# Three parts of 22, 45 and 37 rounds, no reads of crossing rows, and eight steps placed tile by tile

## The edit

- The parts are 22, 45 and 37 rounds (28, 39 and 37 before). The count ahead of everything covers 352 columns (448 before). The count of part 1 runs in 18 rounds, from round 4, in units of 5 groups of 4 tiles, 40 tiles a round (26 rounds, from round 2, units of 3 groups, before).
- The scan chunks are 88 rows for part 0 and 90 for part 1 (112 and 78).
- The rows of crossing nodes are no longer read back with four indirect DMAs: what the scan left in `tail` is used, and only the write remains, earlier.
- The first 8 steps are picked, cast and scattered tile by tile; before it was the first step alone.
- The last 4 gathers of part 1 go behind the read of the last part's crossing rows.
- In the last stage ScalarE takes each square root one group later.

```diff
--- before.py
+++ after.py
@@ -23,6 +23,8 @@
     K = 4
     STEPS = -(-(ET + 1) // K)
     J = 4
+    SINGLE = 2 * J
     ROUNDS = STEPS // J
     COLS = STEPS * K
     assert ROUNDS * J == STEPS and (STEPS - 1) * K == ET and EREST <= P
@@ -30,7 +32,7 @@
     PH = 3
     LAST = PH - 1
-    PRS = [28, 39, 37]
+    PRS = [22, 45, 37]
     R = [n * J * K for n in PRS]
     BASE = [0, PRS[0], PRS[0] + PRS[1]]
     COL0 = [0, R[0], R[0] + R[1]]
@@ -49,21 +51,21 @@
     SQ = UQ - HQ
     CU = R[0] // (UQ * K)
     LQ = R[0] // K - CU * UQ
-    assert 0 < LQ <= UQ and CU % 2 == 0
+    assert 0 < LQ <= UQ
     UF = CU + 1
-    CQ = [0, 3, 2]
+    CQ = [0, 5, 2]
     CB = [0] + [R[ph] // (CQ[ph] * K) for ph in (1, 2)]
     CN = [0, UF, UF + CB[1]]
     CB0 = [0] + [BASE[ph] - CB[ph] // 2 for ph in (1, 2)]
     assert all(CB[ph] * CQ[ph] * K == R[ph] and CB[ph] % 2 == 0 for ph in (1, 2))
-    assert CB0[1] == 2 and CB0[2] > BASE[1]
-    CH = [112, 78]
+    assert CB0[1] >= SINGLE // J == 2 and CB0[2] > BASE[1]
+    CH = [88, 90]
     CP = [4, 2]
     NC = [R[a] // CH[a] for a in range(LAST)]
     SHARE = [2 * F // (CP[a] * J) for a in range(LAST)]
@@ -73,8 +75,8 @@
     assert SCAN1[0] <= BASE[2] and SCAN1[1] + 3 <= ROUNDS
     KB = [0, 2 * NC[0], 2 * NC[0] + 2 * NC[1]]
-    LR = [28, 39]
-    SR = [14, 13]
+    LR = [22, 45]
+    SR = [11, 15]
     PARTS = [44, 126, 126, 126, 126, 44]
     NP2 = len(PARTS)
@@ -87,12 +89,15 @@
     SO_UP = [sum(p[1] for p in pieces[k % 2:k + 1:2]) for k in range(len(pieces))]
-    FIXR, FIXW = BASE[2] + 5, BASE[2] + 10
+    FIXW = BASE[2] + 6
     NPAIR = NT // 2
     PG = 7
     assert 2 * NPAIR == NT and NPAIR % PG == 0
+    GLATE = 4
     G = 4
@@ -201,7 +206,7 @@
         nfT = sb("nfT", [2 * F, P], f32)
         chain = sb("chain", [2 * F, P + 1], f32)
         carry = sb("carry", [P, 2, 2 * F], f32)
-        fixg = sb("fixg", [P, 2, 2 * F], f32)
+        fixg = sb("fixg", [P, 2 * F], f32)
         fixo = sb("fixo", [P, 2, 2 * F], f32)
         xn = sb("xn", [P, NT, D], f32)
         hp = [sb("h0", [P, NT * 2 * F], f32)[:].rearrange("p (t f) -> p t f", t=NT),
@@ -250,7 +255,7 @@
         iotak = iotap.bitcast(bf16).rearrange("p (n k) -> p n k", k=K)
         pM = [banks[:, 6, 256:258 + CX], banks[:, 6, 384:386 + CX]]
         assert 2 + CX <= 128
-        pO = [banks[:, 1, 0:NT], banks[:, 7, P:P + NT]]
+        pO = [banks[:, 1 + b, 0:NT] for b in range(2)]
         pN = banks[:, 7, 0:NT]
         pX = banks[:, 7, :].rearrange("p (k n) -> p k n", k=4)
         pF = banks[:, 4:8, :]
@@ -511,20 +516,12 @@
                     for j in range(J):
                         scatter(i, j, ph)
-            def pair_fix_read(a):
+            def pair_fix_write(a):
                 g.wait_ge(s_so[0], 16 * SO_UP[KB[a + 1] - 2])
                 g.wait_ge(s_so[1], 16 * SO_UP[KB[a + 1] - 1])
                 g.wait_ge(s_init, 16 * (1 + 2 * LAST + 3))
-                for d in range(2):
-                    g.wait_ge(s_fi, 2 * a + d + 1)
-                    if a:
-                        g.wait_ge(s_fo, a)
-                    g.indirect_dma_start(fixg[:, d, :], None, half_dram[a],
-                                         bass.IndirectOffsetOnAxis(fixi[:, 2 * a + d:2 * a + d + 1], 0)).then_inc(s_fg, 16)
-            def pair_fix_write(a):
                 g.wait_ge(s_fo, a + 1)
                 for d in range(2):
                     g.indirect_dma_start(half_dram[a], bass.IndirectOffsetOnAxis(fixi[:, 2 * a + d:2 * a + d + 1], 0),
@@ -535,23 +532,20 @@
                     g.indirect_dma_start(hp[a][:, 2 * m:2 * m + 2, :].rearrange("p t f -> p (t f)"), None, pair_dram[a],
                                          bass.IndirectOffsetOnAxis(pairi[:, a, m:m + 1], 0)).then_inc(s_hp[a][m // PG], 16)
-            g.wait_ge(s_feat[0], 16)
-            g.wait_ge(s_id, 1)
-            for k in range(K):
-                g.wait_ge(s_pos0, k + 1)
-                g.nop(nofuse=True)
-                g.indirect_dma_start(rows_dram[0], bass.IndirectOffsetOnAxis(pos[:, 0, k:k + 1], 0),
-                                     feat[:, 0, k, :], None).then_inc(s_scat[0], 16)
-            for j in range(1, J):
-                scatter(0, j, 0)
-            rounds(1, BASE[1], 0)
+            for s in range(SINGLE):
+                i, j = divmod(s, J)
+                g.wait_ge(s_feat[j], 16 * (i + 1))
+                g.wait_ge(s_id, s + 1)
+                for k in range(K):
+                    g.wait_ge(s_pos0, K * s + k + 1)
+                    g.nop(nofuse=True)
+                    g.indirect_dma_start(rows_dram[0], bass.IndirectOffsetOnAxis(pos[:, j, k:k + 1], 0),
+                                         feat[:, j, k, :], None).then_inc(s_scat[j], 16)
+            rounds(SINGLE // J, BASE[1], 0)
             rounds(BASE[1], BASE[2], 1)
-            rounds(BASE[2], FIXR, 2)
-            pair_fix_read(0)
-            rounds(FIXR, FIXW, 2)
+            rounds(BASE[2], FIXW, 2)
             pair_fix_write(0)
             rounds(FIXW, ROUNDS - 1, 2)
-            pair_fix_read(1)
             for j in range(J - 1):
                 scatter(ROUNDS - 1, j, LAST)
             scatter(ROUNDS - 1, J - 1, LAST, 1, EREST)
@@ -562,12 +556,13 @@
             pair_fix_write(1)
             pair_gathers(0, NPAIR - PG, NPAIR)
             g.wait_ge(s_fw, 64)
-            pair_gathers(1, 0, NPAIR)
+            pair_gathers(1, 0, NPAIR - GLATE)
             g.wait_ge(s_so[0], 16 * SO_UP[KB[LAST] + NP2 - 2])
             g.wait_ge(s_so[1], 16 * SO_UP[KB[LAST] + NP2 - 1])
             g.wait_ge(s_fi, 2 * LAST + 1)
-            g.indirect_dma_start(fixg[:, 0, :], None, scan_dram,
+            g.indirect_dma_start(fixg[:], None, scan_dram,
                                  bass.IndirectOffsetOnAxis(fixi[:, 2 * LAST:2 * LAST + 1], 0)).then_inc(s_fg, 16)
+            pair_gathers(1, NPAIR - GLATE, NPAIR)
             g.wait_ge(s_fs, 16)
             for t in range(NT):
                 g.indirect_dma_start(g1[:, t, :], None, scan_dram,
@@ -713,16 +708,21 @@
                 hots(oh_lo[:, j:j + 1, :, :], 0, P, K * s, 1)
                 hots(oh_hi[:, j:j + 1, :, :], 1, NT, K * s, 1).then_inc(s_oh, 1)
-            def first_tiles():
+            def single_tiles(s, j, i):
+                if i:
+                    v.wait_ge(s_scat[j], 16 * K * i)
                 for k in range(K):
-                    v.wait_ge(s_G0, k + 1)
+                    n = K * s + k
+                    v.wait_ge(s_G0, n + 1)
+                    if n >= 2 * K:
+                        v.wait_ge(s_pos0, n + 1 - 2 * K)
                     nc.vector.scalar_tensor_tensor(
-                        out=picked[:, k, :], in0=pO[k % 2], scalar=1.0, in1=oh_hi[:, 0, :, k],
-                        op0=ALU.mult, op1=ALU.mult, accum_out=posf[:, 0, k:k + 1]).then_inc(s_pick, 1)
-                    v.wait_ge(s_pick, k + 1)
-                    nc.vector.tensor_copy(pos[:, 0, k:k + 1], posf[:, 0, k:k + 1]).then_inc(s_pos0, 1)
-                v.wait_ge(s_pos0, K)
+                        out=picked[:, k, :], in0=pO[k % 2], scalar=1.0, in1=oh_hi[:, j, :, k],
+                        op0=ALU.mult, op1=ALU.mult, accum_out=posf[:, j % 2, k:k + 1]).then_inc(s_pick, 1)
+                    v.wait_ge(s_pick, n + 1)
+                    nc.vector.tensor_copy(pos[:, j, k:k + 1], posf[:, j % 2, k:k + 1]).then_inc(s_pos0, 1)
+                v.wait_ge(s_pos0, K * (s + 1))
                 v.sem_inc(s_pos, 1)
             def pick(s, j):
@@ -815,7 +815,7 @@
                         if last:
                             then(nc.vector.tensor_copy(tail[:, d, :], sc[:, b, 0 if d else n, :]))
-            def sort_round(i, first_round=False, last=False, count=None, scan=None, split=False):
+            def sort_round(i, first_round=False, last=False, count=None, scan=None, split=False, single=False):
                 for j in range(J):
@@ -831,8 +831,8 @@
                                    late_unit=ph == LAST)
                     if scan is not None:
                         scan_step(scan, J * (i - SCAN0[scan]) + j)
-                    if first_round and j == 0:
-                        first_tiles()
+                    if single:
+                        single_tiles(s, j, i)
                     else:
                         pick(s, j)
                         to_int(s, j, i)
@@ -898,12 +898,17 @@
                     crossing(ph, d)
             def change(ph):
-                v.wait_ge(s_fg, 16 * (2 * ph + 2 if ph < LAST else 2 * ph + 1))
+                if ph == LAST:
+                    v.wait_ge(s_fg, 16)
                 if ph:
                     v.wait_ge(s_fw, 32 * ph)
                 for d in range(2 if ph < LAST else 1):
-                    nc.vector.tensor_tensor(fixo[:, d, 0:F], fixg[:, d, 0:F], carry[:, d, 0:F], ALU.add)
-                    last = nc.vector.tensor_tensor(fixo[:, d, F:2 * F], fixg[:, d, F:2 * F], carry[:, d, F:2 * F], ALU.max)
```

(44 more changed lines are left out.)

## What the kernel has to compute

```
row = edge_index[0]                                   # src
seg_sum = segment_sum(edge_attr, row, N)              # edge_attr: [212500, 32]
seg_max = segment_max(edge_attr, row, N)              # 0 where a node has no edge
cnt = segment_sum(ones, row, N)
h = concatenate([seg_sum, seg_max, seg_sum / maximum(cnt, 1), u[0]], axis=1)
h = relu(h @ W1 + b1) @ W2 + b2                       # [97] -> 128 -> 64
out = layernorm(x + h)                                # [12500, 64]
```

## The kernel as it stood

| | |
|---|---|
| time, median of 3 runs | 2450.93 us |
| profiled execution: its own time / its span | 2454.57 us / 2452.8 us |
| busy over the span: GpSimd, TensorE, VectorE, ScalarE | 1803.0, 1794.0, 1534.3, 1232.6 us |
| scatters (L506), count, busy, idle ahead of them | 1657, 1597.9 us, 509.4 us of which 482.5 us "issue" |
| 190 to 400 us (part 0 placed, part 1 counted): busy GpSimd, TensorE, VectorE, ScalarE | 160.05, 163.13, 106.67, 102.66 us |
| 1700 to 1900 us (part 2 placed, part 1 scanned): the same | 151.86, 154.05, 137.59, 98.61 us |

### Profiler output for the unedited kernel

One profiled execution on the slowest core, in us unless ns is written; L12 is line 12 of the kernel. 1 busy time (PEld: TensorE's weight loads), 2 busy tenths in 40 slices (PEclk: granted clock), 3 DMA queues, 4 the chain that ended last, 5 costly groups with the idle time before them and its releaser, 6 DMA issues.

```text
span 2452.8 us, 50214 instructions
## 1 busy us (share of the span) xinstructions
PE 1794.0 (73%) x12453; PEld 1410.6 (58%) x12453; DVE 1534.3 (63%) x7769; ACT 1232.6 (50%) x3975; POOL 1803.0 (74%) x1890
## 2 busy tenths in 40 slices
PE   7887777887877777787777877777777777610198
PEld 6666666666655666665566655555666666510055
DVE  9555554444466666666665457666676767549677
ACT  8554444445444455445544435444454445427722
POOL 0777777777777777777777777777777777777775
PEclk8687777768687677767777658666566656665555
DMA  3111111111315434543443224454545554437522
GB/s 74 24 26 26 26 26 27 27 26 26 89 27 117 95 64 103 118 93 67 100 87 71 42 70 90 110 128 113 135 111 133 114 129 104 97 122 287 198 50 49
DMA packets 584591, 209.50 MB, mean 85 GB/s; under 512 B 541359, under 2 KB 571370, under 8 KB 583226
## 3 DMA queue, kind: packets, MB, share of 16 engines
q1 hardware_dynamic: 524794, 170.62, 29.3%
q0 software_dynamic: 59712, 38.10, 7.3%
HBM read 87.39 MB, written 121.17 MB: 85 GB/s over the span
## 4 chain that ended last, share of the span: by engine, by line
POOL 45%; issue 25%; PE 9%; DVE 9%; DMA 8%; ACT 2%; POOLq 1%; ACTq 0%; DVEq 0%; SPq 0%
POOL sorted_rows L506 41%; DMA sorted_rows<-feat,pos 5%; DVE sc L787 4%; POOL sc L573 4%; PE banks L1126 3%; DMA feat<-in_edge_attr 2%; PE banks L1119 2%; ACT table L1271 1%; DVE sc L621 1%; PE banks L1108 1%; PE banks L1106 1%; PE banks L1098 1%; DVE picked L734 1%; PE banks L1062 1%; POOLq L504 1%
## 5 line engine op out<-in xcount | busy, mean ns | idle before, releaser
L506 POOL DMA_INDIRECT sorted_rows<-feat,pos x1657 | 1597.9, 964 | 509.4 <-issue 482.5
L1126 PE MATMUL banks<-table,work 128*128 128x98 f32 x3328 | 952.0, 380 | 0.0
L1119 PE MATMUL banks<-work 128*128 128x98 bf16 x1664 | 447.7, 269 | 441.9 <-ACT table L1271 441.7
L734 DVE SCALAR_TENSOR_TENSOR picked<-banks,work 128x98 f32<-128x98 f32 x1660 | 330.7, 256 | 679.0 <-PE banks L1127 669.0
L1126 PEld LDWEIGHTS banks<-table,work 128*128 128x128 f32 x3328 | 731.2, 271 | 0.3
L1119 PEld LDWEIGHTS banks<-work 128*128 128x128 bf16 x1664 | 206.2, 124 | 666.3 <-ACT table L1271 660.8
L1271 ACT ACTIVATE table<-banks 128x98 f32<-128x98 f32 x1664 | 422.8, 254 | 158.7 <-PE banks L1119 148.8
L787 DVE TENSOR_TENSOR_SCAN sc<-banks,xs 128x79 f32<-128x79 f32 (+3 forms) x1920 | 488.9, 327 | 2.1
L1127 PE MATMUL banks<-work,earlier 128*128 128x98 bf16 x1664 | 450.5, 271 | 0.0
L1262 ACT ACTIVATE earlier<-banks 128x512 bf16<-128x512 f32 x416 | 248.4, 597 | 365.4 <-PE banks L1108 364.0
L1258 ACT ACTIVATE loT<-banks 128x512 bf16<-128x512 bf16 x416 | 246.2, 592 | 146.1 <-PE banks L1098 131.4
(11 more groups left out here) (169 smaller groups left out, 1484.6 us busy)
## 6 DMA issues: line engine op xcount, KB each, us to landing
scanned_pairs<-sc SPq DMA_DIRECT2D x96, 416.0 KB
scanned_pairs<-sc SPq DMA_DIRECT2D x64, 448.0 KB
sorted_rows<-feat,pos POOLq DMA_INDIRECT x1661
feat<-in_edge_attr SPq DMA_DIRECT2D x415, 64.0 KB
xs<-sorted_rows SPq DMA_DIRECT2D x32, 643.5 KB
scanned_rows<-sc SPq DMA_DIRECT2D x4, 4032.0 KB
xs<-sorted_rows SPq DMA_DIRECT2D x32, 462.0 KB
xs<-sorted_rows SPq DMA_DIRECT2D x4, 2079.0 KB
```

The lines of the kernel that those rows point to most:

```text
L506: g.indirect_dma_start(rows_dram[ph], bass.IndirectOffsetOnAxis(pos[0:parts, j, k:k + 1], 0), feat[0:parts, j, k, :], None).then_inc(s_sca ...
L734: nc.vector.scalar_tensor_tensor(out=picked[:, k, :], in0=pG[:, j % 2, k * NT:(k + 1) * NT], scalar=1.0, in1=oh_hi[:, j, :, k], op0=ALU.mu ...
L1119: mm(C, oh_lo[:, j, :, k], oh_hi[:, j, :, k], start=False, stop=True, skip_group_check=True).then_inc(s_C, 1)
L1126: mm(row, loTf[:, j % 2, k, :], table[:, k % 2, :], start=True, stop=False)
```

## Forecast, written ahead of the run

GpSimd was taken to bound the kernel from first scatter to last gather. Gains of 10 + 2.5 + 5 + 3.7 + 0.5 = 21.7 us off 2450.9 gave 2429.2 us, range 2423 to 2437.

## Timing with the edit

Run time stayed within half a per cent, up by 0.25%.

The changed kernel takes 2454.66 us (median of 22 runs; before 2449.66 us, median of 22): ratio 1.0025, 95% interval 1.0019 to 1.0031. It is 5.0 us slower, where 2429.2 us were forecast. Its profiled execution has a span of 2458.2 us against 2452.8 us before.

The account below looks back on a forecast made before the run.

Parts of the forecast that it names:

- What bounds the kernel: From first scatter to last gather, GpSimd bounds, with one indirect DMA every 1.25 us or so.
- The shorter first count: Before the first scatter, leaving out 96 of 448 columns, 4.8 units at about 2.1 us, gains 10 us.
- Tile by tile for eight steps: At the start, the second step need not wait for a whole step: 2.5 of 4.10 us idle come back.
- Four reads less: In GpSimd's list, four reads of crossing rows go, at 1.25 us each: 5 us gained.
- The heavier count is covered by the lead: In part 1's count, 20 products add 0.42 us a step; ScalarE's 1.4 us wait a step shows enough lead.
- this way to slower: Larger units' products and one-hots lump ahead of the picks; GpSimd starves 0.6 us in 72 steps: 2472 us; slower 0.03.
- The longer scans beside the last part: In the last part, 90-row chunks lengthen VectorE's scans by at most 15%, well within its idle third.
- The four late gathers: At the end, four gathers at 1.25 us fill most of 4.9 us behind the last crossing-row read: 3.7 us gained.
- Later roots: In the last groups, taking the roots later may give 0.5 us.

## Looking back

### Why the prediction was wrong

The main cause of the measured 5 us to slower: the denser count of part 1 made a loop between VectorE and TensorE longer than GpSimd's pace, and that took back 21.7 us, more than the whole head start (19.2 us in a second trace with this loop). One turn of that loop, a unit, spans two steps: VectorE makes the counting one-hots, TensorE waits for them, runs the counting products and places the next step, and only then can VectorE pick and make the next one-hots. With the same kernel and only TensorE's counting products moved one step behind their one-hots, the time was 2435.61 us instead of 2454.66 us. Making the one-hots longer and adding the eight products in the kernel before, both at once, cost 42.7 us, while each alone left the time within 1.2 us of before.

- **What bounds the kernel** was right for most of it: GpSimd issues one indirect DMA every 1.26 us. It failed where it mattered, in the last ten rounds of the count, in which GpSimd waited up to 3.1 us at a time for what the others had to work out.
- **The shorter first count**, 10 us: measured 10.3 us (first scatter at 51.87 instead of 62.17 us).
- **Tile by tile for eight steps**, 2.5 us: mis-sized. From the first scatter to scatter 192, four traces with it take 247.5 to 249.0 us, and two with the old start 249.2 and 249.5 us: about 1 us. At the second step GpSimd's idle time fell from 4.10 us to 2.76, not to 1.6. (The trace of the kernel before itself took 252.0 us, but it also ran a little slower in all later stretches.) With everything of the change but the parts, the kernel was 2.8 us faster than before.
- **Four reads less**, 5 us: right as far as it shows. From scatter 352 to the last, the changed kernel gains 8.0 - 3.3 = 4.7 us on the one before. No run leaves out the reads alone; the last 28 tiles, which held two of them, take 35.3 to 35.4 us in the four traces without and 37.9 to 38.0 us in the four with them.
- **The heavier count is covered by the lead**: this is the step that failed. It put ScalarE's wait for old scatters to land (57.8 us from 190 to 400 us in the kernel before), 1.4 us a step, against 0.42 us a step of more products, and found room. Two faults: it charged TensorE alone, though VectorE's one-hots grew from 1.62 to 2.57 us a unit and stand ahead of the picks and of TensorE's products; and it took an idle time of ScalarE as room for any work, though TensorE runs its counting products in just that time (this second fault is argued from the order of the work, the first is shown). In the kernel before, the longer one-hots alone wiped out that wait, over 2 us a unit for 0.95 us of work; with the eight products alone 45.9 us of it were left, and traces with no more work than before show 44.3 to 57.8 us. Together they need more than is there. The prediction did name this way to slower, one-hots and products in a lump ahead of the picks, with 0.6 us a step in 72 steps and 2472 us, but gave the slower side a chance of only 0.03. A round became 2 us longer, 0.5 us a step, near what that way had said; the first eight rounds of the count ate the lead, so only the last ten paid.
- **The longer scans beside the last part** fit, as was said, but for their start: from 1500 to 2160 us GpSimd waited 4.9 us for positions, 4.3 us before. Where these scans begin, ahead of scatter 1104, it waited 2.9 to 3.1 us once in the three traces with the new parts, 1.2 to 2.2 us in the five with the old ones.
- **The four late gathers**, 3.7 us gained: wrong in sign. The step took the idle time behind the read of the last crossing rows and left out what the read itself waits for, the store of the last scanned rows (so the program; the profile names no releaser). Without four gathers ahead of it GpSimd stood idle for 5.12 us, read at the same distance from the last scatter as before (126.4 and 126.6 us), and then ran the four gathers ahead of the first one that counts: 6.3 us instead of 4.9. Two chains, GpSimd's list and VectorE's scans with their store, end within a microsecond of each other in the kernel before (from the store's issue to the read 6.8 us without a wait, 6.2 us with one), so shortening one gives nothing.
- **Later roots**, 0.5 us gained: wrong in sign too. From the last gather's start to the end it takes 18.1 to 18.3 us in three traces with them, and 17.2 to 17.5 us in five without. VectorE's reciprocal waits for the moved root, in one place 1.69 us where it was 0.45 us before.

With the loop mended the time was 2435.61 us, 6.4 us above the 2429.2 us of the forecast. The two steps at the end are most of that: 4.2 us of gain that did not come, and 1.2 to 2.1 us of loss from the last scatter to the end of the span. The smaller misses, above all at the start, are no larger than what single traces differ by. So the count accounts for 19 us of the 25 us between forecast and result, and the end for most of the rest.

What stays open in part: how much of the loss is TensorE's clock. A turn of the loop took 10.5 us where the step behind the products ran at a granted clock of 1.00, and 11.2 to 11.5 us where it ran at 0.50, against 10.1 us for GpSimd. So the loop is too long at either level, by 0.4 us at the higher and by 1.0 to 1.4 us at the lower one. The granted clock from 190 to 400 us was 0.72 in the changed kernel and 0.82 with the products moved, but a slower clock can follow from the waiting as well as add to it; no run held the one fixed and moved the other. A low clock alone did not cost the time: with the old parts it was 0.71, and scatters 192 to 352 took 203.5 us.

### What to carry to other kernels

Slack that a trace shows on one engine is not room that any work may use. Where two engines hand work to and fro in program order, write down the loop that runs through both, put each added piece at its place in it, and compare its period with the pace of the engine that bounds. An engine should use what another makes at least one step later, if a second buffer is there: here that was worth 19 us for one changed line. And when work is pulled out from ahead of a wait, look at what else that wait is for, before counting the gap behind it as gained.

### What the runs showed of the hardware

More work on TensorE went with a higher clock in one pair of traces. With eight more products in each unit in the kernel before, its granted clock from 190 to 400 us was 0.85 (before: 0.75), and with the longer one-hots, in which TensorE waits, 0.72. But with the count of the kernel before and the rest of the change it was 0.71, so the mean moves by itself too. The same kind of matmul pair ran at both levels within seven microseconds of one trace of the changed kernel:

```profile
305.31 0.57 PE L1133 MATMUL banks<-table,work 128*128 128x98 f32 x2
...
306.34 0.42 PE L1133 MATMUL banks<-table,work 128*128 128x98 f32 x2
...
312.62 0.71 PE L1133 MATMUL banks<-table,work 128*128 128x98 f32 x2
```

The Trainium skill, "TensorE: Matmul & The Clock Gate", section "Part 1: The HAM clock gate", states two levels, 1.2 and 2.4 GHz; the trace agrees, with a pair of 0.42 us at a granted clock of 1.00 (306 to 312 us), pairs of 0.71 us at 0.50 (300 to 305 us, and 313 to 314 us), and the one of 0.57 us where the level changed. So a faster clock may have paid part of what the eight products cost; no run separates the two.

The time also spread more where the loop and not GpSimd set the pace: the 22 runs of the changed kernel lie between 2451.18 and 2465.3 us, those of the kernel before between 2447.34 and 2452.85 us, and the four with the products moved between 2434.82 and 2436.89 us. Why is not shown.
